# A fused attention and mixture-of-experts layer: the leftover context product and the maxima pair change places in the first key tile of each attention unit

### What does this kernel compute?

```python
def reference(x, W_attn, W_out, b_out, gate_w, ...):      # x: (2, 1024, 256) f32
    xn = layernorm(x)
    # attention: 16 query heads of 16, 4 key/value heads (values of 64), full softmax over 1024 keys
    scores = einsum('bkgqd,bkld->bkgql', qg, k) / D_K ** 0.5
    probs = softmax(scores, axis=-1)
    ctx = einsum('bkgql,bkle->bkgqe', probs, v)
    attn = ctx @ W_out + b_out
    # feed-forward: a base expert for every token, and the best 2 of 8 experts, weighted
    return x + attn + ffn(xn)
```

### Which lines change?

In the first key tile of a unit (kt == 0, for every unit but the first) TensorE issued the scores, the maxima pair of unit lu + 2, and then the last weighted product of unit lu - 1. Now it issues the scores, the last weighted product of unit lu - 1, and then the maxima pair. The other seven key tiles, and all other engines' programs, are as before; the instructions are the same.

```diff
             for lu in range(UNITS):
                 for kt in range(8):
                     scores(lu, kt)
+                    if kt == 0 and lu:
+                        weighted(lu - 1, 7)
                     if lu + 2 < UNITS:
                         fill_pair(lu + 2, kt)
                     if kt:
                         weighted(lu, kt - 1)
-                    elif lu:
-                        weighted(lu - 1, 7)
                     for name in misc_of(lu, kt):
                         misc(lu, name)
```

### What did one profiled run look like?

The page is one execution under the profiler, slowest core; times in us unless marked ns, Lnnn a source line. Parts: engine busy times, 40 slices in busy tenths (PEclk is TensorE's granted clock), DMA queues, the critical chain, the costliest instruction groups (busy, mean ns, idle before and its releaser), DMA issues.

```text
span 936.7 us, 15127 instructions
## 1 busy us (share of the span) xinstructions
PE 888.5 (95%) x4822; PEld 482.9 (52%) x4823; DVE 622.7 (66%) x982; ACT 440.4 (47%) x723; POOL 636.4 (68%) x370
## 2 busy tenths in 40 slices
PE   4967999999989999899999999999999999999998
PEld 3646788887768677533333333333333333332587
DVE  5866655455445676577778777777777777773675
ACT  2741223222223222366666666666666666667300
POOL 5920779444431000299999999999999999999700
PEclk9987999999999999999999999999999999999999
DMA  9997531133551112312221121212332423101472
GB/s 335 321 284 241 179 113 51 45 118 118 158 145 45 40 40 63 86 40 64 64 57 59 39 75 46 62 48 63 102 95 70 119 68 97 35 30 35 127 233 73
DMA packets 128909, 95.58 MB, mean 102 GB/s; under 512 B 33168, under 2 KB 119440, under 8 KB 128848
## 3 DMA queue, kind: packets, MB, share of 16 engines
q1 hardware_dynamic: 120464, 75.84, 27.6%
q0 software_dynamic: 4736, 14.68, 4.8%
q10 hardware_dynamic: 3648, 4.27, 1.3%
HBM read 55.05 MB, written 39.71 MB: 101 GB/s over the span
## 4 chain that ended last, share of the span: by engine, by line
PE 45%; POOL 28%; issue 18%; DVE 3%; DMA 2%; ACT 1%; SPq 1%; ACTq 0%; POOLq 0%; DVEq 0%
POOL big L540 14%; POOL big L545 14%; PE ps_f L1118 10%; PE ps L1139 9%; PE ps_s L1118 4%; PE ps L1263 4%; PE ps_f L1315 3%; PE ps_s L1315 3%; PE ps_f L1125 2%; DMA xt_in<-xd 2%; PE ps_s L1249 2%; PE ps_f L1081 2%; PE ps L1230 1%; PE ps_s L1100 1%; PE ps_s L1077 1%
## 5 line engine op out<-in xcount | busy, mean ns | idle before, releaser
L945 DVE TENSOR_REDUCE mpart<-ps_f 128x2 f32<-128x1024 f32 x240 | 288.2, 1211 | 109.2 <-PE ps_f L1240 102.6
L696 ACT ACTIVATE big<-ps_s 128x1024 f32<-128x1024 f32 x256 | 261.7, 1022 | 123.0 <-PE ps_s L1249 106.3
L540 POOL TENSOR_TENSOR big<-big 128x1024 f32<-128x1024 f32 x128 | 299.0, 2368 | 0.5
L1263 PE MATMUL ps<-big,mid 128*64 128x512 f32 x1024 | 276.2, 617 | 4.1 <-ACT r_eq L671 0.4
L545 POOL TENSOR_TENSOR big<-big 128x1024 f32<-128x1024 f32 x64 | 150.9, 2363 | 114.9 <-ACT big L696 114.8
L1249 PEld LDWEIGHTS ps_s<-QT_r,KT_r 64*128 64x128 f32 x512 | 47.6, 183 | 169.5 <-ACT big L696 149.4
L1249 PE MATMUL ps_s<-QT_r,KT_r 64*128 64x512 f32 x512 | 127.6, 495 | 2.1 <-ACT big L696 0.9
L1263 PEld LDWEIGHTS ps<-big,mid 128*64 128x64 f32 x1024 | 51.5, 134 | 97.4 <-issue 96.5
L1240 PE MATMUL ps_f<-KT_r,QT_r 64*128 64x512 f32 x480 | 95.1, 393 | 0.0
L1118 PE MATMUL ps_f<-big_r,xT_hi 128*128 x232 | 76.8, 412 | 0.0
L1139 PE MATMUL ps<-big_r,wrk_r 128*128 x312 | 62.3, 298 | 6.1 <-DVE w_in_r L797 2.3
(11 more groups left out here) (159 smaller groups left out, 1296.5 us busy)
## 6 DMA issues: line engine op xcount, KB each, us to landing
qd<-big SPq DMA_DIRECT2D x16, 512.0 KB, 4.1
mid<-qd SPq DMA_DIRECT2D x32, 256.0 KB, 3.0
cd<-big SPq DMA_DIRECT2D x32, 256.0 KB, 2.1
big<-cd SPq DMA_DIRECT2D x14, 512.0 KB, 5.4
xt_in<-xd SPq DMA_DIRECT2D x39, 128.0 KB, 2.1
yd<-wrk SPq DMA_DIRECT2D x39, 128.0 KB, 1.7
big<-L_ffn_expert_gate_up SPq DMA_DIRECT2D x4, 1024.0 KB, 6.3
big<-L_ffn_expert_gate_up POOLq DMA_DIRECT2D x4, 1024.0 KB, 6.4
```

The costliest lines, as they stand in the source:

```text
L540: nc.gpsimd.tensor_tensor(o, o, probs[:, kt, :, :], ALU.add).then_inc(t_add, 1)
L696: nc.scalar.activation(probs[:, kt, :, :], ps_s[:, :].rearrange("p (h q) -> p h q", h=2), ACT.Exp, scale=SCALE).then_inc(t_e, 1)
L945: V.tensor_reduce(mpart[:, v % 2, 4 * qt:4 * qt + 4].rearrange("p (e k) -> p e k", k=2)[:, :, kc], ps_f[kc][:, :].rearrange("p (e k) -> p ...
L1263: last = mm(ps_ctx[e * DV:(e + 1) * DV, :], v_nat[:, lu // 4 % 2, kt, :], probs[:, kt, e, :], start=kt == 0, stop=kt == 7)
```

### What were the times without the change?

| what | value |
| --- | --- |
| time, median of 3 | 939.62 us (935.85 to 939.78) |
| the profiled execution's own time | 938.66 us |
| its span | 936.7 us |
| TensorE matmul busy | 888.5 us (95%) |
| TensorE weight load busy | 482.9 us (52%) |
| GpSimd busy | 636.4 us (68%) |
| VectorE busy | 622.7 us (66%) |
| ScalarE busy | 440.4 us (47%) |
| mean granted TensorE clock | 0.989 |

### What was expected?

TensorE's order was taken as the bound in a steady attention unit, except the second key tile, which waits for ScalarE's context copy. Hiding that wait gives 25 x 0.18 = 4.5 us: 939.6 - 4.5 = 935.1 us, range 933.4 to 939.2.

### What happened to the run time?

The edit hardly moved the run time (-0.48%).

The kernel with the change takes 933.67 us (median of 13 runs, 930.28 to 935.17), against 937.19 us for the kernel before in 13 runs (the 939.62 us above was the median of the first three). The ratio is 0.9952, 95% interval 0.9938 to 0.9967: 0.48% faster, clear of noise, or 4.5 us of 937.19 with an interval of 3.1 to 5.8 us. It is a ratio of means (937.7 and 933.3 us); the two medians are only 3.5 us apart.

A forecast was written before the change was run, and what follows sets the result against it.

The forecast's parts named there:

- the wait for the copy bounds the second of a unit's eight key tiles: Second key tile: scores to weighted product take 0.86 us, against 0.67 us one tile later, waiting for ScalarE's context copy.
- The forecast slack: Second key tile: the copy was to end near 604.48, before TensorE needs the bank at about 604.65.
- the gain is 0.2 us a unit: Each attention unit: leftover product about 0.3 us earlier, so the copy ends before TensorE gets there; gain 0.2 us.
- this discount: Scores without a pair behind them may give a little back, so 0.18 us a unit was taken, not 0.2.
- only 25 units count: GpSimd's additions run back to back from unit 25, so savings of units 26 to 29 are lost; 25 x 0.18 us.
- VectorE, which reduces the maxima, is not hurt by the later pair: Maxima pair 1 us later, but VectorE is busy normalising until 603.88, so its reduction moves by under 0.1 us.
- The likely way to slower: Pair after the product delays next scores 0.3 us a unit, leaving 0.1 us over in 25 units: 942 us; slower 0.05.
- The forecast of 4.5 us: Whole kernel: total gain from 25 units at 0.18 us each, taken off 939.6 us.
- The chances: Whole kernel: faster by over 0.5% 0.46, within 0.5% 0.49, slower 0.05.

### Why was the prediction right in its mechanism and wrong in one term?

The main cause: before, TensorE waited about 0.2 us in each of 29 of the attention's 32 units for ScalarE to copy the previous unit's context, the sum of its weighted values, out of its bank in PSUM, the memory that matmuls accumulate in (0.60 us, started only when the leftover product, the last one of that sum, had ended). With the leftover product issued ahead of the maxima pair, the pair of score blocks for the unit after next, the copy is done 0.24 us earlier in the unit, TensorE has other work during it, and the wait is gone. The kernel went from 937.19 to 933.67 us (ratio 0.9952, 0.9938 to 0.9967). Its attention stage, from the first scores to the first output matmul, went from 490.67 to 485.37 us in the profiled executions. The proof is the old order with the copy cut to a quarter of its columns: 933.84 us, ratio 0.9955, and a stage of 485.68 us, nearly the same gain without any change of order. With the short copy in the new order the stage took 485.36 us, so nothing was added to the change (ratio 0.9961, 0.9947 to 0.9975).

- That the wait for the copy bounds the second of a unit's eight key tiles, and that the change hides it: right. The copy now starts as the first exponential ends (598.11) and ends at 598.70, 0.18 us before TensorE starts the product that needs the bank, at 598.88. The forecast slack was 0.17 us.
- That the gain is 0.2 us a unit, of which scores without a pair behind them give a little back, so 0.18: this discount is the step that failed. The gain was 0.21 us: a unit without a transposition of keys went from 15.16 to 14.95 us. With the copy cut short in the old order a unit took 14.96 us, so 0.20 us of it is the wait for the copy, and the new order adds 0.01 us where 0.02 us was taken off. Scores followed at once by the product do take longer, 0.42 us in place of 0.34 us. But the maxima pair behind the product takes 0.34 us and the next scores only 0.23 us (597.98, 598.32 and 598.55), where before the scores of both tiles took 0.34 us. With no wait in either order, as the short copy shows, from a unit's first scores to its first weighted product the old order took 2.34 us and the new one 2.33 us.
- That only 25 units count, because GpSimd's additions of the exponentials run back to back from unit 25 to the end: right. 25 x 0.21 = 5.25 us, and the stage became 5.30 us shorter. Units 26 to 29 do save their 0.21 us each, but the last two units then wait for GpSimd: 1.37 us in all, against 0.72 us before. With GpSimd's last addition of each unit cut short in both orders, the stage of the new order was 6.08 us shorter than that of the old one, or 29 x 0.21.
- That VectorE, which reduces the maxima, is not hurt by the later pair: right in its consequence, wrong in its size. Its first reduction starts 2.07 us behind the unit's scores (596.55 to 598.62) against 1.80 us (602.31 to 604.11), so 0.27 us later and not under 0.1 us; the unit became shorter all the same.
- The likely way to slower, that the pair behind the product holds up the next scores by 0.3 us: the scores of the second tile start 1.77 us after those of the first (596.55 to 598.32) against 1.67 us (602.31 to 603.98). They are held up by 0.10 us, but their product follows after 0.56 us in place of 0.86 us, since it no longer waits: together 2.33 us in place of 2.53 us. So this way to slower did not come.
- The forecast of 4.5 us lies in the interval of the runs (3.1 to 5.8 us), and the ratio that it gives, 0.9952, is the measured one. That they agree so closely is partly luck: the stage, free of what lies ahead of it, gained 5.30 us, and the medians of the whole kernel differ by 3.5 us. The time of 935.1 us was 1.4 us too high, since its base of 939.6 us, a median of three, was 2.4 us above that of 13 runs.
- The chances leaned, at 0.49 to 0.46, to a change within 0.5%, and not to a faster kernel. The discount of 0.02 us a unit did that: 25 x 0.2 = 5.0 us is 0.53%, 4.5 us is 0.48%; with the measured 0.21 us a unit it would have been 5.25 us, or 0.56%. The measured 0.48% does lie within 0.5%, but the kernel is faster clear of noise, and the discount rested on nothing that was measured.

The page of the profile nearly hid all this: TensorE's busy share was 95% on both sides, and in the stretch 590 to 620 us of before it was busy for 29.76 of 30 us although it lost 0.2 us in each unit. Ahead of the weighted products it was idle for 4.1 us before and 0.5 us after, and of both only 0.4 us, in the last two units, are put down to the copy; no line of the page puts the loss of 29 x 0.2 = 5.8 us down to it. The Trainium skill says in "Trainium Kernel Development and Optimization", Performance Expectations, that matmul busy time is a bad measure of how close a kernel is to its limit, as matmuls are pipelined; this trace agrees.

### What carries over to other kernels?

Where one PSUM bank is accumulated, copied out and accumulated again, look at the distance from start to start of the matmuls around the copy and compare it with the same distance one tile later: the excess is the wait, even where the engine counts as busy. Issue the product that ends an accumulation as early as its operands allow, and put independent work between it and the next use of the bank. Then ask which engine has the next smallest reserve: here GpSimd, whose waits for exponentials fell from two of 0.58 us in four units to one of 0.39 us, already took 0.78 us of a possible 6.08 us. Behind it stands ScalarE's exponential: in unit 30, which has no maxima pairs, the scores of the second tile still start 1.61 us after those of the first (838.71 and 840.32 us, with the exponential in between), only 0.06 us under the 1.67 us of a full tile.

### What did the runs show of the hardware?

- Three pairs of 64-row matmuls in a row run closer than alone: the first takes 0.34 us from start to start, the second 0.23 us, the third 0.33 us to the weighted product. A lone pair ahead of a weighted product takes 0.42 us. The prediction took something off for the regrouping; it came out even within 0.01 us.
- ScalarE's copy out of PSUM took 0.60 us for 512 columns and 0.28 us for 128, so (0.60 - 0.28) / 384 = 0.83 ns a column and about 0.17 us fixed. The Trainium skill, "ScalarE: Activation LUTs", What ACT_TABLE_LOAD costs, states 0.833 ns an element and 186 ns fixed for an activation whose scale and bias are immediate values. The runs agree with the first and come near the second.
- In the first 100 us of the profiled executions the mean granted TensorE clock was 0.91 before and 0.97 after, and the attention began 3.06 us apart. The clock was at 2.4 GHz (1.00) in the first 50 us, with TensorE busy for 35.34 and 35.47 us; in the next 50 us part of the time fell to 1.2 GHz, for a mean of 0.83 and 0.93, with TensorE busy for 36.57 and 35.95 us. That the clock made all of the difference was not tested.
